# A mixture-of-experts layer and a two-way selective scan: a softplus in two functions, another order of the first transfers, and half of the carry copies given to ScalarE

## The chip, the cores and the metric

One Trainium2 chip, one of its cores. The metric is the device time of one execution, in microseconds (us); the median over the runs is given. Engines are named as in the profile: PE is TensorE's matmul (PEld its weight load), DVE is VectorE, ACT is ScalarE, POOL is GpSimd, SP is SyncE, which here issues all transfers.

## What is computed

The input is 8 images of 96 channels by 4096 pixels. First layer, per pixel:

```python
logits = tokens @ router_w.T + router_b                  # 4 experts, the best 2 weighted by softmax
out   += gates[e] * (gelu(tokens @ fc1_w[e].T + fc1_b[e]) @ fc2_w[e].T + fc2_b[e])
x      = x + scale * out
```

Second layer, a selective scan over the 4096 pixels of each image, once forward and once backward, with 192 channels of 16 states each:

```python
xz = layernorm(x) @ W_in;  xr, z = split(xz)
xr = silu(causal_conv4(xr) + conv_b);  dbl = xr @ W_xproj
dt = softplus(dbl[:, :6] @ W_dt + b_dt);  Bm, Cm = dbl[:, 6:22], dbl[:, 22:38];  A = -exp(A_log)
h  = exp(dt * A) * h + (dt * xr) * Bm                    # per channel and state, in order of the pixels
y  = (sum over states of h * Cm + xr * D) * silu(z)
out = (y_forward @ W_out + y_backward @ W_out) * 0.5 + x
```

## The kernel before

**Tiling.** The scan of an image is cut into 8 chunks of 512 pixels. One chunk in one direction is a *body*; there are 16 bodies for an image (8 forward, then 8 backward, called reverse here) and 128 in all, made in pairs (even, odd). The 192 x 16 = 3072 rows of state are 24 tiles of 128 rows (`NT`), in 6 *batches* of 4 tiles (`NB`, `BATCH`), numbered s = 0 to 5. Batches 0 and 1 are called low (`LOW = 2`), their dt and dt*x come from the 64 low channels; batches 2 to 5 are high.

**What one body n does, engine by engine.** The position i = 0 to 23 in the loops of ScalarE and VectorE is the tile.

- ScalarE (`body` of `act`, L1136 to L1195): at each i `exp_dA` writes exp(dt*A) of tile i+2 into a ring of 3 PSUM banks (`LEAD = 2`, `RING = 3`), so it waits for the scan of tile i-1 (L1076). Between these it does the odd jobs in a fixed order: `seed_x` (L1003, at i = 0 of even bodies, puts x into the bank in which the experts' output is summed), the softplus of the next body (`softplus_start`, `copy_bc`, `softplus_log`, L1046 to L1060, at i = 0 to 3), `copy_b`, `evacuate` and `seed` for y, `copy_x2` (i = 6), the layer norm, three gelus with a table load on each side (i = 11), three or four silus with a table load on each side (i = 19).
- VectorE (L1396 to L1414): `make_dt` (L1330, adds max(x, 0) to the softplus's logarithm) at i = 4 for the low channels and at i = 6 for the high ones, one `tensor_tensor_scan` for each tile (L1361), `times_b` for a high batch (L1345) ahead of tiles 7, 11, 15 and 19, three gatings of the experts' hidden layer (L1325), and in reverse bodies two `gate_y` (L1366).
- GpSimd (L1479 to L1494): `times_x` (dt*x, L1439) for the next body, `times_b` (L1458) for its two low batches, and for each batch of this body `times_c` (L1461): it waits for the batch's last scan, copies the last column of its four tiles to `carry` (L1465, 128x4, the start of the next chunk's scan), waits for this copy, and multiplies the batch by C in place (L1467).
- TensorE sums each batch over the states (`sum_states`, L781), and does the experts and projections of coming chunks in a fixed order (L864 to L930). In an even body this order is: the experts' first three outputs (L726), the sums of batches 4 and 5 of the body before, the other three outputs and the bias (L730), which `copy_x2` waits for.
- SyncE (L585 to L627): dt and dt*x (tile `S`), B and C go to DRAM and come back replicated over the partitions (`store_low`, `load_low`, `store_bc`, `load_b`, `load_c`, `store_high`, `load_high`). SyncE is one in-order queue of waits and transfers.

The batch's buffer in `X` is one of five slots, so VectorE's `times_b` for a batch waits until an earlier batch in that slot has been multiplied by C on GpSimd and summed on TensorE (`summed_before`, L60). Batch 5's `times_b` (i = 19) needs the sum of batch 2 of the same body.

**The prologue** does the router for all images, six pieces of the experts (j = 0 to 5) and the first softplus: at j = 4 (`AT_D0`) ScalarE runs the softplus, VectorE `make_dt` after its six gatings (L1391), GpSimd `times_x`, `normalise(4)` (L1431) and then the first two `times_b` (L1458), SyncE `store_x2`, `store_bc`, `load_b`, `load_c`, `store_low`, `load_low`, `store_high`, `load_high` (L539 to L548).

All order is written out by hand; semaphores count completed steps (`s_scan`, `s_carry`, `s_sp`, `s_sum` and so on).

Of the kernel before, what the change touches and what calls it, by code (L numbers as in the profile page):

```python
# [10 lines left out]
CH = 512  # L11
# [8 lines left out]
BODIES = 2 * NCH  # L20
LN_EPS = 1e-5


# [203 lines left out]
def moe_mamba(nc, A):  # L227
# [3 lines left out]
    with ctx:  # L231
# [138 lines left out]
        s_scan = sem("h_ready")  # L370
        s_carry = sem("carry_ready")
        s_hc = sem("hC_ready")
        s_sum = sem("y_summed")
# [18 lines left out]

        block = ctx.enter_context(nc.Block())


# [17 lines left out]
        def _(sp):  # L413
# [125 lines left out]
            for j in range(LAST):  # L539
                store_x2(0, j, j, PROLOGUE.by[f"p{j}"])  # L540
                if j == AT_D0:
                    store_bc(0, 0)
                    load_b(0, 0)
                    load_c(0)
                    store_low(0, 0)
                    load_low(0, 0)
                    store_high(0, 0)
                    load_high(0, 0)  # L548
# [391 lines left out]
        def _(act):  # L940
# [100 lines left out]


            LOG = (S[:, 0, :], S[0:DR, 2, :])
            ROWS_OF = (P, DR)

            def softplus_start(k, u, b):  # L1046

                act.wait_ge((s_shi, s_slo)[k], b * 32 + 32)
                A_(LOG[k], begin(u, f"D{k}")[0:ROWS_OF[k], :], ACT.Abs).then_inc(s_sp[k], 1)
                act.wait_ge(s_sp[k], b * 3 + 1)  # L1050
                A_(LOG[k], LOG[k], ACT.Exp, scale=-1.0).then_inc(s_sp[k], 1)

            def softplus_log(k, b):
                act.wait_ge(s_sp[k], b * 3 + 2)
                A_(LOG[k], LOG[k], ACT.Ln, bias=1.0).then_inc(s_sp[k], 1)

# [13 lines left out]
            def exp_dA(n, i, par):  # L1070

                if i == 0:
                    act.wait_ge(s_lo, n * 64 + 64)
                if i == LOW * BATCH:
                    act.wait_ge(s_hi, n * 64 + 64)
                act.wait_ge(s_scan, n * NT + (i - RING + 1 + 8))  # L1076
                _, group = tile(i)
                dt = lo[:, group - HIGH, :] if i < LOW * BATCH else hi[:, par, group, :]
                A_(p_a[i % RING][:, :], dt, ACT.Exp, scale=amat[:, column(i):column(i) + 1]).then_inc(s_exp, 1)  # L1079

            def seed(n, low, par):
# [54 lines left out]
            def body(img, q, rev, odd, last, before, pc, u, even, ahead):  # L1136
# [4 lines left out]
                for i in range(NT):  # L1141
# [5 lines left out]
                    if i == 0:  # L1147
                        if second:
                            seed_x(u, pc)
                        softplus_start(1, u, n + 1)  # L1150
                    if i == 1:
                        copy_bc(u, n + 1)
                        softplus_log(1, n + 1)
                    if i == 2:
                        softplus_start(0, u, n + 1)
                    if i == 3:
                        softplus_log(0, n + 1)
# [38 lines left out]

            bodies(body)
            act.wait_ge(s_tail, 1)
            A_(xf[:, :], p_b[0:C, :], ACT.Copy).then_inc(s_tail, 1)
# [3 lines left out]
        def _(dve):  # L1203
# [126 lines left out]
            def make_dt(k, u, b):  # L1330

                dve.wait_ge(s_sp[k], b * 3 + 3)
                free(u, f"D{k}", V.scalar_tensor_tensor(LOG[k], p_w[u.at[f"D{k}"][0]][0:ROWS_OF[k], :], 0.0, LOG[k],
                                                        op0=ALU.max, op1=ALU.add))

# [12 lines left out]
            def scan(n, i, rev, par, head):  # L1348
                s, j = divmod(i, BATCH)
                if j == 0:  # L1350
# [4 lines left out]
                    if not head:  # L1355
                        dve.wait_ge(s_carry, n * NB + (s + 2 - NB))
                dve.wait_ge(s_exp, n * NT + (i + 1))
# [16 lines left out]
            for j in range(FIRST):  # L1374
# [3 lines left out]
                for i in ROUTED[j]:  # L1378
                    add_logits(i, by[f"r{i}"])
                for m in range(HT):  # L1380
                    gate_hidden(m, u)
                if j == 0:
# [7 lines left out]
                if j == AT_D0:  # L1390
                    for k in (1, 0):  # L1391
                        make_dt(k, by["d0"], 0)
                    gates(2, 1, IMGS)
                    dve.sem_inc(s_ready, 1)

            def body(img, q, rev, odd, last, before, pc, u, even, ahead):  # L1396
# [4 lines left out]
                for i in range(NT):  # L1401
                    if i == 4:
                        make_dt(1, u, n + 1)
                    if i == 6:
                        make_dt(0, u, n + 1)
                        if fin:
# [14 lines left out]
        def _(pool):  # L1421
            G = nc.gpsimd
            pool.sem_inc(s_hc, 1)
            pool.sem_inc(s_xn, 1)
            pool.sem_inc(s_carry, 1)
            G.memset(wr[:, :], 0.0).then_inc(s_wr, 1)
# [34 lines left out]
            def times_c(n, s, par, rev):  # L1461
                if s == 0:
                    pool.wait_ge(s_c, n * 64 + 64)
                pool.wait_ge(s_scan, n * NT + (BATCH * (s + 1) + 8))
                G.tensor_copy(carry[:, BATCH * s:BATCH * s + BATCH], X[:, slot(par, s), :, 0 if rev else CH - 1]).then_inc(s_carry, 1)  # L1465
                pool.wait_ge(s_carry, n * NB + (s + 2))
                G.tensor_tensor(batch(par, s), batch(par, s), quads(cR, par, s), ALU.mult).then_inc(s_hc, 1)  # L1467


            for j in range(LAST):  # L1470
                if j == AT_D0:
                    for k in (1, 0):
                        times_x(k, PROLOGUE.by["d0"], 0)
                normalise(j)
                if j == AT_D0:
                    for s in range(LOW):
                        times_b(0, s, 0)

            def body(img, q, rev, odd, last, before, pc, u, even, ahead):  # L1479
# [69 lines left out]
```

## Time and profile before

| what | value |
|---|---|
| median of 3 runs | 5707.55 us (5702.18 to 5709.67) |
| the profiled execution, its own time | 5689.39 us |
| its span, from first to last instruction | 5687.6 us |
| busy share PE / DVE / ACT / POOL | 79% / 92% / 78% / 90% |
| granted TensorE clock, mean | 0.821 |
| DMA | 954.68 MB, mean 168 GB/s, queue q1 busy 70.4% of 16 engines' span |

The profiled execution is 18 us below the median of the unprofiled ones, so differences are worked out inside the profile and then taken from the median. VectorE and GpSimd are both busy nine tenths of the time from the start of the first body (at about 218 us) to the end; no engine is full. So the busy shares alone don't say what an instruction is worth, and the waits between the engines have to be read.

### The profile page before, as it was taken

What the parts mean: (1) busy time and instruction counts of PE and PEld (TensorE: products, weight loads), DVE (VectorE), ACT (ScalarE), POOL (GpSimd) and SP (SyncE); (2) the same over time, 40 slices, a digit from 0 to 9 for tenths busy, and PEclk for the clock granted to TensorE, in tenths of its full rate; (3) what the DMA queues carried; (4) which work ended last, traced back from release to release, by engine and by line L of the source; (5) the groups of instructions that cost most, each with busy time, mean ns of one, the idle gap of its engine ahead of it and who ended that gap; (6) DMA issues with size and microseconds to landing.
All of it is one profiled execution on the core that took longest, in us unless ns stands there. A gap on an engine that the chain in (4) does not pass through costs nothing.

```text
span 5687.6 us, 47285 instructions
## 1 busy us (share of the span) xinstructions
PE 4485.6 (79%) x12946; PEld 1323.8 (23%) x12946; DVE 5245.5 (92%) x4449; ACT 4435.3 (78%) x6737; POOL 5145.4 (90%) x2121
## 2 busy tenths in 40 slices
PE   8777887778877888778887788777887788876676
PEld 3222222222222222222222222222222222221121
DVE  2699999999999999999999999999999999999998
ACT  3578888888888878878888888888888888887675
POOL 0499999999999999999999999999999999999998
PEclk8887887788887888888887788887888788887777
DMA  4476777677776777776777777676777777776776
GB/s 112 112 176 166 174 178 168 164 175 174 170 178 162 170 176 174 167 176 165 173 175 166 170 177 172 167 178 162 173 179 166 171 173 170 173 173 160 173 174 153
DMA packets 417569, 954.68 MB, mean 168 GB/s; under 512 B 56624, under 2 KB 56873, under 8 KB 382744
## 3 DMA queue, kind: packets, MB, share of 16 engines
q1 hardware_dynamic: 417304, 951.65, 70.4%
q8 instruction: 105, 1.72, 0.1%
q14 instruction: 160, 1.31, 0.1%
HBM read 770.08 MB, written 181.36 MB: 167 GB/s over the span
## 4 chain that ended last, share of the span: by engine, by line
POOL 27%; DVE 18%; PE 17%; ACT 14%; DMA 12%; issue 9%; SPq 2%; POOLq 0%; DVEq 0%; ACTq 0%
POOL X L1467 17%; DVE X L1361 13%; POOL X L1458 8%; PE ps L747 4%; DVE X L1345 4%; PE ps L726 4%; ACT ps L1079 4%; DMA bc_d<-bc 3%; PE ps L781 3%; DMA lo_d<-bc 2%; DMA lo<-lo_d 2%; DMA out<-xf 2%; DMA hi_d<-S 2%; DMA xf<-x_d 1%; DVE hid L1325 1%
## 5 line engine op out<-in xcount | busy, mean ns | idle before, releaser
L1467 POOL TENSOR_TENSOR X<-X,cR 128x2048 f32<-128x2048 f32 x768 | 3477.8, 4528 | 61.8
L1361 DVE TENSOR_TENSOR_SCAN X<-ps,carry,X 128x512 f32<-128x512 f32 x2688 | 3262.6, 1263 | 137.4 <-ACT ps L1079 136.3
L1079 ACT ACTIVATE ps<-hi,amat 128x512 f32<-128x512 f32 x2048 | 1377.3, 682 | 672.9 <-DVE X L1361 668.8
L781 PE MATMUL ps<-X,red 128*32 128x512 f32 x6144 | 911.1, 671 | 486.8 <-POOL X L1467 486.2
L1458 POOL TENSOR_TENSOR X<-lo,bR 128x2048 f32<-128x2048 f32 x258 | 1167.8, 4527 | 68.9 <-DMA lo<-lo_d 68.2
L1345 DVE TENSOR_TENSOR X<-hi,ps 128x2048 f32<-128x2048 f32 x512 | 1159.8, 2265 | 49.1 <-PE ps L781 49.0
L747 PE MATMUL ps<-win,w_u 97*128 97x512 f32 (+1 forms) x2080 | 1159.3, 710 | 2.9 <-ACT xr L1034 0.9
L1079 ACT ACTIVATE ps<-lo,amat 128x512 f32<-128x512 f32 x1026 | 687.3, 677 | 121.5 <-DVE X L1361 104.3
L762 PE MATMUL ps<-xr,wd 128*96 128x512 f32 (+1 forms) x520 | 432.1, 928 | 276.0 <-ACT xr L1034 218.9
L747 PEld LDWEIGHTS ps<-win,w_u 97*128 97x128 f32 (+1 forms) x2080 | 390.0, 198 | 693.5 <-issue 690.5
L1361 DVE TENSOR_TENSOR_SCAN X<-ps,X 128x512 f32<-128x512 f32 x384 | 445.5, 1205 | 47.0 <-ACT ps L1079 36.5
L726 PE MATMUL ps<-hid,w 128*96 128x512 f32 x768 | 410.1, 672 | 63.8 <-ACT ps L1008 60.9
L672 PE MATMUL ps<-xp,w 96*128 96x512 f32 x696 | 413.3, 705 | 6.6 <-ACT gT L959 4.1
L781 PEld LDWEIGHTS ps<-X,red 128*32 128x32 f32 x6144 | 130.1, 113 | 1181.9 <-POOL X L1467 629.4
L763 PE MATMUL ps<-xr,wd 65*96 65x512 f32 (+1 forms) x520 | 390.9, 846 | 0.0
L1325 DVE TENSOR_TENSOR hid<-ps,hid 128x512 f32<-128x512 f32 x384 | 256.5, 670 | 84.9 <-PE ps L717 84.7
L1465 POOL COPY carry<-X 128x4 f32<-128x4 f32 x768 | 143.6, 187 | 204.5 <-DVE X L1361 204.1
L955 ACT ACT_TABLE_LOAD x249 | 319.5, 1283 | 4.5
L1067 ACT ACTIVATE ps<-bR 128x512 f32<-128x512 f32 x512 | 298.1, 582 | 0.0
L752 PE MATMUL ps<-win,w_g 97*128 97x512 f32 x256 | 164.0, 727 | 134.6 <-ACT xr L1034 134.6
L964 ACT ACTIVATE hid<-ps,b 128x512 f32<-128x512 f32 x384 | 240.3, 685 | 20.9 <-PE ps L676 11.2
L1431 POOL TENSOR_TENSOR xnp<-xc,sq 96x512 f32<-96x512 f32 x64 | 81.3, 1270 | 185.7 <-ACT sq L1027 185.7
(125 smaller groups left out, 3969.2 us busy)
## 6 DMA issues: line engine op xcount, KB each, us to landing
hi<-hi_d SPq DMA_DIRECT2D x516, 512.0 KB, 8.2
bR<-bc_d SPq DMA_DIRECT2D x516, 256.0 KB, 4.6
cR<-bc_d SPq DMA_DIRECT2D x516, 256.0 KB, 7.3
lo<-lo_d SPq DMA_DIRECT2D x516, 256.0 KB, 4.6
hi_d<-S SPq DMA_DIRECT2D x258, 256.0 KB, 8.3
y_d<-yf SPq DMA_DIRECT2D x128, 256.0 KB, 10.4
yb<-y_d SPq DMA_DIRECT2D x112, 256.0 KB, 9.9
win<-xn_d SPq DMA_DIRECT2D x130, 195.1 KB
```

What stands on the lines that cost most here:

```text
L672: ready(u, f"H{m}", mm(begin(u, f"H{m}")[:, :], w1[:, P * m:P * m + P], xp[:, :], start=True, stop=True))
L726: mm(p_all[u.at["Y2"][0]][0:C, :], w2[:, m, :], hid[:, m, :], start=False, stop=False, skip_group_check=True)
L747: last = mm(out[0:m, :], w_u[:, t, a:a + m], win[:, par, at:at + CH], start=(t == 0), stop=(t == TAPS - 1))
L762: mm(out[0:m, :], w_d[0][:, a:a + m], xr[0][:, par, :], start=True, stop=False)
L763: ready(u, name, mm(out[0:m, :], w_d[1][:, a:a + m], xr[1][0:DR + 1, par, :], start=False, stop=True))
L781: last = mm(p_y[GRP * j:GRP * j + GRP, :], red[:, :], X[:, slot(par, s), j, :], start=False, stop=(s in (LOW - 1, NB - 1)), skip_group_che ...
L955: nc.scalar.preload_act_table_set("natural_log_exp_and_others")
L1079: A_(p_a[i % RING][:, :], dt, ACT.Exp, scale=amat[:, column(i):column(i) + 1]).then_inc(s_exp, 1)
L1345: V.tensor_tensor(X[:, slot(par, s), :, :], hi[:, par, HIGH:2 * HIGH, :], p_b[:, :].unsqueeze(1).to_broadcast([P, BATCH, CH]), ALU.mult).t ...
L1361: V.tensor_tensor_scan(h, a, h, 0.0 if head else carry[:, i:i + 1], ALU.mult, ALU.add).then_inc(s_scan, 1)
L1458: G.tensor_tensor(batch(par, s), lo[:, LOW:2 * LOW, :].unsqueeze(1).to_broadcast([P, 2, 2, CH]), quads(bR, par, s), ALU.mult).then_inc(s_b ...
L1467: G.tensor_tensor(batch(par, s), batch(par, s), quads(cR, par, s), ALU.mult).then_inc(s_hc, 1)
```

## The change

Three edits, which are made together:

1. *Softplus.* ScalarE took Abs, Exp(-|x|), Ln(1 + ...), and VectorE added max(x, 0). Now ScalarE takes Exp(x) and Ln(1 + ...), and VectorE takes max(min(log, 17.5), x) in the same one instruction. ScalarE's softplus steps and VectorE's `make_dt` stand one tile earlier or more.
2. *Carries.* For batches 0, 3 and 5 ScalarE makes the copy into `carry`, in place of GpSimd: batch 0 at i = 4, batch 3 at i = 16, batch 5 at i = 0 of the next body, behind `exp_dA(2)`, `seed_x` and the first Exp of the softplus. GpSimd waits for ScalarE's semaphore ahead of these batches' `times_c`, and VectorE ahead of the next chunk's scans.
3. *Prologue.* SyncE sends and loads the low rows ahead of `store_x2(4)` and `load_c`; GpSimd does the first two `times_b` ahead of `normalise(4)`; VectorE does `make_dt` between its gatings at j = 4.

```diff
+SURE = 17.5
...
+        BY_SCALAR = (0, 3, NB - 1)
+        BY_POOL = tuple(s for s in range(NB) if s not in BY_SCALAR)
+
+        def carry_of(par, s, rev):
+
+            return carry[:, BATCH * s:BATCH * s + BATCH], X[:, slot(par, s), :, 0 if rev else CH - 1]
+
+        def carries_kept(n, s):
+
+            if s in BY_SCALAR:
+                return s_ca, n * len(BY_SCALAR) + BY_SCALAR.index(s) + 1
+            return s_carry, n * len(BY_POOL) + BY_POOL.index(s) + 1
...
             for j in range(LAST):
-                store_x2(0, j, j, PROLOGUE.by[f"p{j}"])
                 if j == AT_D0:
                     store_bc(0, 0)
                     load_b(0, 0)
-                    load_c(0)
                     store_low(0, 0)
                     load_low(0, 0)
+                store_x2(0, j, j, PROLOGUE.by[f"p{j}"])
+                if j == AT_D0:
+                    load_c(0)
                     store_high(0, 0)
                     load_high(0, 0)
...
             def softplus_start(k, u, b):
 
                 act.wait_ge((s_shi, s_slo)[k], b * 32 + 32)
-                A_(LOG[k], begin(u, f"D{k}")[0:ROWS_OF[k], :], ACT.Abs).then_inc(s_sp[k], 1)
-                act.wait_ge(s_sp[k], b * 3 + 1)
-                A_(LOG[k], LOG[k], ACT.Exp, scale=-1.0).then_inc(s_sp[k], 1)
+                A_(LOG[k], begin(u, f"D{k}")[0:ROWS_OF[k], :], ACT.Exp).then_inc(s_sp[k], 1)
 
             def softplus_log(k, b):
-                act.wait_ge(s_sp[k], b * 3 + 2)
+                act.wait_ge(s_sp[k], b * 2 + 1)
                 A_(LOG[k], LOG[k], ACT.Ln, bias=1.0).then_inc(s_sp[k], 1)
...
+            def keep_carry(n, s, par, rev):
+
+                act.wait_ge(s_scan, n * NT + (BATCH * (s + 1) + 8))
+                A_(*carry_of(par, s, rev), ACT.Copy).then_inc(s_ca, 1)
...
                         if second:
                             seed_x(u, pc)
                         softplus_start(1, u, n + 1)
+                    if i == 0 and before is not None:
+                        keep_carry(n - 1, NB - 1, nxt, before)
+                    if i in (4, 16):
+                        keep_carry(n, i // BATCH - 1, par, rev)
+                    if i == 0:
+                        softplus_log(1, n + 1)
                     if i == 1:
                         copy_bc(u, n + 1)
-                        softplus_log(1, n + 1)
+                        softplus_start(0, u, n + 1)
                     if i == 2:
-                        softplus_start(0, u, n + 1)
-                    if i == 3:
                         softplus_log(0, n + 1)
...
             def make_dt(k, u, b):
 
-                dve.wait_ge(s_sp[k], b * 3 + 3)
-                free(u, f"D{k}", V.scalar_tensor_tensor(LOG[k], p_w[u.at[f"D{k}"][0]][0:ROWS_OF[k], :], 0.0, LOG[k],
-                                                        op0=ALU.max, op1=ALU.add))
+                dve.wait_ge(s_sp[k], b * 2 + 2)
+                free(u, f"D{k}", V.scalar_tensor_tensor(LOG[k], LOG[k], SURE, p_w[u.at[f"D{k}"][0]][0:ROWS_OF[k], :],
+                                                        op0=ALU.min, op1=ALU.max))
...
                     if not head:
-                        dve.wait_ge(s_carry, n * NB + (s + 2 - NB))
+                        semaphore, value = carries_kept(n - 1, s)
+                        dve.wait_ge(semaphore, value)
...
                 for m in range(HT):
+                    if j == AT_D0 and m in (1, 3):
+                        make_dt(int(m == 1), by["d0"], 0)
                     gate_hidden(m, u)
...
                 if j == AT_D0:
-                    for k in (1, 0):
-                        make_dt(k, by["d0"], 0)
                     gates(2, 1, IMGS)
...
-                    if i == 4:
+                    if i == 3:
                         make_dt(1, u, n + 1)
+                    if i == 5:
+                        make_dt(0, u, n + 1)
                     if i == 6:
-                        make_dt(0, u, n + 1)
                         if fin:
                             gate_y(n - 1, False, nxt)
...
-                pool.wait_ge(s_scan, n * NT + (BATCH * (s + 1) + 8))
-                G.tensor_copy(carry[:, BATCH * s:BATCH * s + BATCH], X[:, slot(par, s), :, 0 if rev else CH - 1]).then_inc(s_carry, 1)
-                pool.wait_ge(s_carry, n * NB + (s + 2))
+                if s in BY_POOL:
+                    pool.wait_ge(s_scan, n * NT + (BATCH * (s + 1) + 8))
+                    G.tensor_copy(*carry_of(par, s, rev)).then_inc(s_carry, 1)
+                semaphore, value = carries_kept(n, s)
+                pool.wait_ge(semaphore, value)
                 G.tensor_tensor(batch(par, s), batch(par, s), quads(cR, par, s), ALU.mult).then_inc(s_hc, 1)
...
                     for k in (1, 0):
                         times_x(k, PROLOGUE.by["d0"], 0)
-                normalise(j)
                 if j == AT_D0:
                     for s in range(LOW):
                         times_b(0, s, 0)
+                normalise(j)
```

## Rows read from the trace of the kernel before

**Rows 1.** The page, its first part: busy us, share of the span, instructions.

```profile
PE 4485.6 (79%) x12946; PEld 1323.8 (23%) x12946; DVE 5245.5 (92%) x4449; ACT 4435.3 (78%) x6737; POOL 5145.4 (90%) x2121
```

**Rows 2.** The costliest groups: line, engine, operation, out<-in, count | busy us, mean ns | idle before.

```profile
L1467 POOL TENSOR_TENSOR X<-X,cR 128x2048 f32<-128x2048 f32 x768 | 3477.8, 4528 | 61.8
L1361 DVE TENSOR_TENSOR_SCAN X<-ps,carry,X 128x512 f32<-128x512 f32 x2688 | 3262.6, 1263 | 137.4 <-ACT ps L1079 136.3
...
L1465 POOL COPY carry<-X 128x4 f32<-128x4 f32 x768 | 143.6, 187 | 204.5 <-DVE X L1361 204.1
```

**Rows 3.** Who waited for whom: us in total, times, the longest.

```profile
DVE X L1361 <- ACT ps L1079: 172.8, 192, 6.0
...
DVE X L1345 <- PE ps L781: 49.0, 44, 3.6
```

**Rows 4.** Stretches: image 4's forward bodies, then its reverse bodies; busy us of each engine.

```profile
2957.06:3293.87 336.81, 261.24 (x756) 75.74 (x748) 322.10 (x267) 276.16 (x419) 320.51 (x133) 0.79 0.71 169
3293.87:3639.11 345.24, 284.84 (x828) 85.01 (x828) 329.21 (x280) 278.78 (x426) 321.15 (x134) 0.86 0.72 173
```

**Rows 5.** GpSimd in order of time, forward: an even body's third batch, the odd body's second.

```profile
3055.97 0.19 POOL L1465 COPY carry<-X 128x4 f32<-128x4 f32 x1 [2.42 <-DVE X L1361]
...
3092.59 4.53 POOL L1467 TENSOR_TENSOR X<-X,cR 128x2048 f32<-128x2048 f32 x1
```

**Rows 6.** The chain of waits in the same stretch, pieces in order of time.

```profile
3109.43 1.04 PE ps L781 x8
...
3138.88 0.19 POOL carry L1465
```

**Rows 7.** VectorE in order of time, forward: the three stalls of a pair of bodies.

```profile
3042.25 1.28 DVE L1361 TENSOR_TENSOR_SCAN X<-ps,carry,X 128x512 f32<-128x512 f32 x1 [0.27 <-ACT ps L1079]
...
3060.46 1.28 DVE L1361 TENSOR_TENSOR_SCAN X<-ps,carry,X 128x512 f32<-128x512 f32 x1 [1.30 <-ACT ps L1079]
...
3110.57 2.29 DVE L1345 TENSOR_TENSOR X<-hi,ps 128x2048 f32<-128x2048 f32 x1 [0.77 <-PE ps L781]
```

**Rows 8.** The start of an even forward body: GpSimd's sixth batch, ScalarE's seed, TensorE's sum.

```profile
3119.41 0.58 ACT L1008 ACTIVATE ps<-xp 96x512 f32<-96x512 f32 x1
...
3121.07 4.53 POOL L1467 TENSOR_TENSOR X<-X,cR 128x2048 f32<-128x2048 f32 x1
...
3125.66 1.06 PE L781 MATMUL ps<-X,red 128*32 128x512 f32 x8 [1.74 <-POOL X L1467]
```

**Rows 9.** ScalarE's groups by shape: the high rows' Abs, and its smallest operation.

```profile
L1049 ACT ACTIVATE S<-ps 128x512 f32<-128x512 f32 x129 | 77.0, 597 | 3.1
...
L1120 ACT ACTIVATE amat<-amat 128x24 f32<-128x24 f32 x1 | 0.2, 207 | 0.0
```

**Rows 10.** Reverse bodies: VectorE behind gelus and silus, GpSimd's sixth batch, ScalarE's seed.

```profile
3396.79 1.28 DVE L1361 TENSOR_TENSOR_SCAN X<-ps,carry,X 128x512 f32<-128x512 f32 x1 [0.83 <-ACT ps L1079]
...
3413.69 7.16 DVE L1361 TENSOR_TENSOR_SCAN X<-ps,carry,X 128x512 f32<-128x512 f32 x6 [1.80 <-ACT ps L1079]
...
3459.88 0.58 ACT L1008 ACTIVATE ps<-xp 96x512 f32<-96x512 f32 x1
...
3460.08 4.55 POOL L1467 TENSOR_TENSOR X<-X,cR 128x2048 f32<-128x2048 f32 x1
```

**Rows 11.** The prologue's end: VectorE, GpSimd's first batch, SyncE's queue.

```profile
189.66 1.27 DVE L1333 SCALAR_TENSOR_TENSOR S<-ps,S 64x512 f32<-64x512 f32 x2
...
206.51 1.29 DVE L1325 TENSOR_TENSOR hid<-ps,hid 128x512 f32<-128x512 f32 x2 [0.17 <-PE ps L717]
...
218.06 4.57 DVE L1361 TENSOR_TENSOR_SCAN X<-ps,X 128x512 f32<-128x512 f32 x4 [10.26 <-POOL X L1458]
...
213.52 8.98 POOL L1458 TENSOR_TENSOR X<-lo,bR 128x2048 f32<-128x2048 f32 x2 [8.85 <-DMA lo<-lo_d]
...
198.80 0.60 SPq L486 DMA_DIRECT2D lo_d<-bc  x1
...
206.61 1.75 SPq L516 DMA_DIRECT2D lo<-lo_d  x4
```

More of the change, by code:

```diff
@@ L371, in moe_mamba @@
         s_carry = sem("carry_ready")
+        s_ca = sem("carry_kept_by_scalar")
         s_hc = sem("hC_ready")
@@ L1197, in _ @@
             bodies(body)
+            keep_carry(IMGS * BODIES - 1, NB - 1, 1, 1)
             act.wait_ge(s_tail, 1)
@@ L1424, in _ @@
             pool.sem_inc(s_xn, 1)
-            pool.sem_inc(s_carry, 1)
             G.memset(wr[:, :], 0.0).then_inc(s_wr, 1)
```

## The prediction

> **What bounds the kernel now.** I began with the busy shares [rows 1]: DVE 92%, POOL 90%, ACT and PE near 78%. No engine is full, so the period of a body is set by rings of waits. The costliest groups [rows 2] show what the change touches: GpSimd's 768 carry copies take 187 ns each, and GpSimd starts the multiplication 0.27 us after the copy began, so a copy costs 0.27 us of GpSimd's time. The waits [rows 3] show where VectorE, the fullest engine, loses time: 172.8 us behind ScalarE's exponentials, 49.0 us behind TensorE's sums. The stretches of image 4 [rows 4] give a bound. Over its 8 forward bodies VectorE is busy 322.10 of 336.81 us, over its 8 reverse ones 329.21 of 345.24. So it idles 14.7 and 16.0 us, 30.7 for an image and some 245 us for eight. No rearrangement that leaves VectorE's work as it is (this one does) can bring more than that from the bodies. GpSimd is busy 320.5 and 321.2 us of the same stretches.
>
> Then the lists in order of time, to see which waits end last. Forward, a pair of bodies has three VectorE stalls [rows 7]. *Stall a* (0.27 us, tile 5 of an even body): ScalarE is late with its exponentials because the seed and six softplus operations stand among them. *Stall b* (1.30, tile 14, even): ScalarE comes late out of its gelus. *Stall c* (0.77 here, before tile 19, odd): the sum of batch 2 is late. Stall c closes a ring. GpSimd waits 2.42 us for a scan and starts the even body's third batch at 3055.97, works without a gap to the end of the odd body's second batch at 3092.59 + 4.53 = 3097.12 [rows 5], TensorE needs until 3110.47 for that sum, the projections and the next sum [rows 6], VectorE starts at 3110.57 [rows 7], and GpSimd's next third batch waits for it until 3138.88 [rows 6]. That is a ring of 82.9 us in which everything counts, GpSimd's copies too. Stall b has another cause: TensorE waits 1.74 us for GpSimd's batch 5 [rows 8] before it can finish the experts' output, on which ScalarE's later work (copy, layer norm, gelus) hangs. Here GpSimd started batch 5 only 1.66 us after ScalarE's seed.
>
> In reverse VectorE stalls behind gelus (0.83) and behind the silu block at tile 22 (1.80) [rows 10]. The silu block starts from a scan, holds two table loads and up to four silus, and nothing of the change is in it.
>
> **The change, part by part.**
>
> *Softplus.* Two of six ScalarE operations in a body go, 0.6 us each [rows 9], and the scaled Exp becomes the plain one, which reads PSUM where the Abs did. VectorE's two operations keep shape and operands, so I cost them at nothing. Their move by a tile costs VectorE nothing if the logarithms are there: the low one is done by some 2.7 us after the scan that starts the body's third exponential (exponential 0.67, seed, Exp, copy, Ln), and three scans at a little under 1.2 us ahead of it take 3.5. Stall a, 0.3 us in even bodies, should go. Unless a later stall takes it back: the even body's tile 14 is tied to the seed, which doesn't move. In odd bodies this stretch had no stall, so there the shorter ScalarE queue gives nothing. The softplus therefore matters less by its 1.2 us of ScalarE time than by the 0.3 in front of GpSimd's third batch, which in an even forward body waits for tile 11.
>
> *Carries.* GpSimd loses three copies in a body, 3 x 0.27 = 0.81 us. ScalarE gains three. A 128x4 copy does not occur there; below it is nothing, above it the 207 ns of the 128x24 operation [rows 9], the nearest in size, and I take 0.2. Batches 0 and 3 are copied right behind an exponential that waited for the same scan (i = 4 waits for tile 3, i = 16 for tile 15), so ScalarE waits no longer than before and nothing queues behind a new wait. But GpSimd now gets the carry at one exponential plus one copy, 0.65 + 0.2, after the scan, where its own copy took 0.27. Where GpSimd arrives late that is hidden. At batch 0 it arrives late by more than this, and it gains the full 0.27. At batch 3 of an even body it arrives about when ScalarE is done, and I give it 0.06. Batch 5 is the delicate one. ScalarE copies it behind the seed and the first Exp: 0.58 and 0.6 less the overlap, then the copy, so in even bodies GpSimd can start no earlier than about 1.4 us after the seed began. In [rows 8] it started at 1.66 and gains 0.27; in [rows 10] at 0.20 and would lose 1.2. In odd bodies there is no seed and GpSimd starts later than that anyway.
>
> Now the ring of 82.9 us forward: on GpSimd it loses 0.06 + 0.27 + 0.27 = 0.6 (bounds: 0.81 if no ScalarE copy is late, 0 if each takes what it gives), and 0.3 of stall a. Stall b's chain loses what batch 5 arrives earlier, from 0 to 0.8; I take 0.4, since the floor of 1.4 cuts off about half. Both rings run through the same VectorE, so the gain of a pair is between the smaller (0.4) and their sum (1.3). I take the sum, 1.3: what stall a and b give lets GpSimd's third batch start earlier and so shortens the ring of stall c as well. Over 32 forward pairs that is 42 us; bounds 13 and, if GpSimd's full 0.81 and the full 0.8 come through, 32 x (0.81 + 0.3 + 0.8) = 61.
>
> The Trainium skill (ScalarE: Activation LUTs, "What ACT_TABLE_LOAD costs") gives an operation without pointer operands 186 ns plus 0.833 ns for an element, of which some 93 ns overlap with the next: by that the 128x24 operation takes 206 ns, where the trace has 207 [rows 9], and a 128x4 copy would hold ScalarE 0.1 us, the floor behind the seed would be 1.3, and the forward sum would grow by about 3 us.
>
> *Reverse.* 32 pairs. Stall a is gone but gelus' 0.83 behind it take nearly all of it. The silus' stalls stay. GpSimd idles more here (24.1 of 345.2 us against 16.3 of 336.8 forward [rows 4]), so its relief is worth little: VectorE's waits on sums before `times_b` are 49.0 us in all [rows 3], stall c at 0.77 in 32 pairs is 25 of them, and some 0.5 a pair in reverse may hang on it. Against that stands batch 5 of odd bodies, whose start moves from 0.2 after the seed [rows 10] to 1.4. I take a gain of 0.3 a pair, 10 us; bounds: a gain of 0.9 (0.5 and the 0.3 of stall a, with GpSimd's help for the gelus), a loss of 0.6.
>
> *Prologue.* VectorE's first scan starts at 218.06 after 10.26 us of waiting for GpSimd, which waited 8.85 us for the low rows [rows 11]. With `make_dt` inside the gatings, dt is ready about 5 us earlier than 189.66 (it passes five and three gatings, of 0.65 us each at the least, by the two in 1.29 us [rows 11], and VectorE waited for TensorE between them). `store_low` goes in front of four transfers of C, and no longer behind `store_x2(4)`. Before, its second transfer was issued at 198.80 and the load at 206.61, 7.8 us later, and GpSimd started 6.9 us after that. I put the store near 188 and the load near 194, GpSimd's first batch at 200. Then VectorE isn't free before 206.51 + 1.29 = 207.8, plus about a microsecond by which its two operations delay the gatings (TensorE's experts, ScalarE and the j = 5 gatings all hang on these). So the first scan is at 209, 9 us earlier, and late next is VectorE itself. `normalise(4)` now waits behind two batches, until about 209 in place of 203.4; SyncE's `store_xn(4)` and behind it the first body's window, piece, B and low transfers come 6 us earlier in place of 9, and GpSimd's second pair of low batches waits longer by that. I take 7; bounds 2 and 12. `load_c` is pushed back about 2 us and isn't needed before the first `times_c`; the high rows are needed 8 scans after the start and shift with it.
>
> The sum: 42 + 10 + 7 = 59 us in the profiled execution of 5689.39. From the median: 5707.55 - 59 = 5649. Differences are assumed the same for both.
>
> **Rivals.**
>
> *Absorbed.* VectorE's stalls behind gelus and silus have parts that hang on ScalarE's own chain (table loads, seed), and stall b and c may swap: what c loses b gains. Then only the prologue and a few microseconds of stall c are left, 0 to 20 us, about 5697. For: 192 of VectorE's waits are on ScalarE, and only 44 on TensorE's sums [rows 3]. Against: TensorE's 1.74 us behind batch 5 [rows 8].
>
> *Slower: batch 5 waits for ScalarE.* The copy behind seed and Exp holds GpSimd to about 2.0 us after the last scan (exponential 0.65, seed and Exp 1.1, copy 0.2), in every passage from an odd to an even body. Where GpSimd comes at 0.2 [rows 10] it starts 1.2 later, its sum comes later, and with it the experts' output, the gelus and tile 14. It decides from the point at which GpSimd reaches batch 5 less than 1.4 us after the seed in most pairs, forward too (a GpSimd that is faster by 0.8 gets there sooner, so it is self-made). At 0.6 us in each of 64 pairs less the prologue's 7, and nothing gained in the rings: +31, 5739; in the reverse pairs alone, +12, 5720. Against: in [rows 8] GpSimd comes 0.3 us after that point, and it has 2.42 us to spare later in the even body [rows 5].
>
> *Both stalls fall.* With batch 5 at its floor everywhere, stalls a, b and c could shrink by 2.5 us of the 3.7 that VectorE idles in a forward pair (14.7 / 4, [rows 4]): 80 us, with reverse and prologue 97 to 115, so 5600.
>
> *Not what it says.* The prologue's load of the low rows may be held by the transfers of B rather than by its place in the queue, and gain 2 in place of 7; that shifts any case by 5.
>
> **From cases to numbers.** Forecast (a gain of 25 to 90): 0.60. Absorbed: 0.17. Both fall (over 90): 0.13. Slower: 0.10. A measurement of this kernel can tell 0.2%, 11 us, from no change. Faster by more than that: the forecast, both fall and a third of the absorbed, 0.79; within it: most of the rest of the absorbed, 0.12; slower: 0.09. The range goes from the far case's 5600 to 5704, which takes in nearly all of the absorbed and leaves out the slower case and the end of the far one.
>
> **What would show it.** GpSimd's busy time falls by 384 copies, some 72 us in the table of groups, and its waits at L1467 behind ScalarE appear, mostly at batch 5 of odd bodies; ScalarE's rises by 384 copies of 0.2 (77) and falls by 258 Abs (151). The first scan is at 209, the low load is issued near 194. Stall a is absent; stalls b and c shrink to about 0.9 and 0.3; the silu stall at tile 22 stays at 1 to 1.8. A forward image half takes 5 us less than 336.8, a reverse half 1 us less. I am wrong if stall b is as long as before or longer while c is gone, if GpSimd waits over a microsecond for ScalarE at batch 5 and TensorE's sum behind it is later relative to the seed, or if the prologue's first scan stands at 214 or later.

## The result, and the profile after

The changed kernel takes 5684.72 us (median of 12 runs, 5661.98 to 5694.54), the kernel before in the same comparison 5701.72 (12 runs, 5694.36 to 5715.38). The ratio is 0.9966 [0.9956, 0.9977]: 13 to 25 us faster, about 19 (the two medians are 17.0 apart), where 59 were forecast and a median of 5649.

The two profiled executions can't show that difference by their totals. The one of before (5689.39) lies 12 us below its median here, the one of after (5688.73, span 5686.9) 4 us above its own. What follows reads counts, waits and single chains from them, and leaves the time to the runs.

The page's first part, after, against [rows 1]:

```profile
PE 4461.4 (78%) x12946; PEld 1313.2 (23%) x12946; DVE 5250.7 (92%) x4449; ACT 4314.0 (76%) x6863; POOL 5083.4 (89%) x1737
```

The work did what the change says: GpSimd has 384 instructions and 62.0 us less, ScalarE 121.3 us less though it has 126 instructions more. The groups, against [rows 2, 3] (the last line is from the list that keeps shapes apart):

```profile
L1497 POOL TENSOR_TENSOR X<-X,cR 128x2048 f32<-128x2048 f32 x768 | 3473.6, 4527 | 64.3 <-ACT carry L1101 32.1
...
L1486 POOL TENSOR_TENSOR X<-lo,bR 128x2048 f32<-128x2048 f32 x258 | 1168.4, 4529 | 127.0 <-DMA lo<-lo_d 126.1
...
L1494 POOL COPY carry<-X 128x4 f32<-128x4 f32 x384 | 71.9, 187 | 212.4 <-DVE X L1389 211.6
...
L1101 ACT ACTIVATE carry<-X 128x4 f32<-128x4 f32 x384 | 74.4, 194 | 0.5 <-DVE X L1389 0.5
```

A carry copy costs ScalarE 194 ns, as taken (0.2). But look at the right-hand side: GpSimd now idles 126.1 us in front of the first product of the low rows. The waits of after (us in total, times, longest):

```profile
DVE X L1389 <- ACT ps L1096: 192.0, 165, 3.8
...
POOL X L1486 <- DMA lo<-lo_d: 126.1, 93, 11.7
ACT yf L1111 <- PE ps L799: 118.3, 59, 6.8
ACT x2p L1012 <- PE ps L748: 114.5, 41, 17.1
...
POOL X L1497 <- ACT carry L1101: 32.1, 55, 1.6
...
DVE X L1372 <- PE ps L799: 30.1, 33, 2.2
```

and the same lines of before, which were not among [rows 3]:

```profile
ACT x2p L994 <- PE ps L730: 98.6, 40, 17.0
...
POOL X L1458 <- DMA lo<-lo_d: 68.2, 64, 8.8
ACT yf L1089 <- PE ps L781: 53.3, 31, 9.0
```

This is an account of where GpSimd's relief went. 384 copies at 0.27 us from start to start are 104 us. Its wait for the low rows grew by 126.1 - 68.2 = 57.9, and 32.1 of waiting for ScalarE's copies is new: 90 of the 104 came back as waits. Part of ScalarE's relief went the same way: its waits for TensorE's sums and output grew by 65.0 and 15.9 us. VectorE's wait for ScalarE's exponentials rose from 172.8 to 192.0, that for TensorE's sums fell from 49.0 to 30.1: the one grew by what the other lost.

So the halves of image 4 hardly moved (columns as in [rows 4]): 336.44 against 336.81 forward, 346.89 against 345.24 in reverse.

```profile
2951.14:3287.58 336.44, 251.12 (x744) 73.09 (x748) 320.48 (x265) 266.59 (x422) 316.38 (x109) 0.82 0.72 170
3287.58:3634.47 346.89, 290.17 (x836) 85.46 (x828) 330.36 (x281) 272.43 (x437) 317.28 (x110) 0.85 0.73 172
```

What GpSimd waits for is read from the chain of waits of after, in a body of image 5 (start, us, what; releases, most issues and times of a few hundredths left out):

```profile
3674.34 0.60 ACT bc L1077
...
3674.96 7.63 DMA bc_d<-bc
...
3682.60 0.30 SPq L520
...
3684.34 0.45 SPq L502
...
3684.83 5.17 DMA lo_d<-bc
...
3691.38 5.57 DMA lo<-lo_d
...
3697.02 4.54 POOL X L1486
3701.55 4.48 POOL X L1497
3706.03 4.46 POOL X L1486
...
3710.70 9.04 POOL X L1497 x2
...
3719.79 1.06 PE ps L799 x8
```

ScalarE copies B and C; their store needs 7.63 us to land. SyncE's `load_b` waits for that landing, and `store_low` stands behind it in the queue. Its rows are ready when GpSimd has made dt*x for the low channels:

```profile
3679.26 1.26 POOL L1467 TENSOR_TENSOR bc<-S,xr 64x512 f32<-64x512 f32 x1
```

So they are ready at 3680.52 and issued at 3684.34, 3.8 us later; over all bodies the median is 5.1 us. Then the low rows go out (5.17) and back (5.57), and only then can GpSimd form the first product. Its batches run without a gap behind it, TensorE's sum comes from the last, and the experts, the layer norm and the gelus hang on that sum. The chain begins at i = 1 of a body, where the change leaves ScalarE's copy of B and C. If a faster GpSimd arrives at the product earlier, it waits longer; before it waited there 64 times, after 93 times. In all, SyncE waits for the landing of B and C 960.6 us:

```profile
SPq L520 <- DMA bc_d<-bc: 960.6, 129, 9.4
```

### The profile page after: what moved, and what is told of

It is laid out like the page before. It is cut to its first block, busy times and chain, and to the rows that moved or that the text cites. A ratio compares the mean times of both kernels' runs of the same rounds, so it can differ in the third digit from the quotient of the medians.

```text
span 5686.9 us, 47026 instructions
## 1 busy us (share of the span) xinstructions
PE 4461.4 (78%) x12946; PEld 1313.2 (23%) x12946; DVE 5250.7 (92%) x4449; ACT 4314.0 (76%) x6863; POOL 5083.4 (89%) x1737
## 4 chain that ended last, share of the span: by engine, by line
DVE 22%; DMA 18%; POOL 18%; PE 16%; ACT 13%; issue 9%; SPq 4%; POOLq 0%; DVEq 0%; ACTq 0%
DVE X L1389 15%; POOL X L1497 12%; DMA bc_d<-bc 5%; POOL X L1486 5%; DVE X L1372 4%; PE ps L765 3%; PE ps L744 3%; ACT ps L1096 3%; DMA lo_d<-bc 3%; DMA out<-xf 3%; DMA hi_d<-S 3%; DMA lo<-lo_d 2%; PE ps L799 2%; DMA xf<-x_d 2%; ACT hid L982 1%
## 5 line engine op out<-in xcount | busy, mean ns | idle before, releaser
L1497 POOL TENSOR_TENSOR X<-X,cR 128x2048 f32<-128x2048 f32 x768 | 3473.6, 4527 | 64.3 <-ACT carry L1101 32.1
L1486 POOL TENSOR_TENSOR X<-lo,bR 128x2048 f32<-128x2048 f32 x258 | 1168.4, 4529 | 127.0 <-DMA lo<-lo_d 126.1
L1372 DVE TENSOR_TENSOR X<-hi,ps 128x2048 f32<-128x2048 f32 x512 | 1158.3, 2262 | 35.4 <-PE ps L799 30.1
L765 PE MATMUL ps<-win,w_u 97*128 97x512 f32 (+1 forms) x2080 | 1144.4, 702 | 3.4 <-ACT xr L1052 0.9
L744 PE MATMUL ps<-hid,w 128*96 128x512 f32 x768 | 394.0, 649 | 32.5 <-ACT ps L1026 29.1
L1494 POOL COPY carry<-X 128x4 f32<-128x4 f32 x384 | 71.9, 187 | 212.4 <-DVE X L1389 211.6
L780 PEld LDWEIGHTS ps<-xr,wd 128*96 128x96 f32 (+1 forms) x520 | 124.1, 264 | 563.2 <-ACT xr L1052 305.0
```

The lines of the kernel that those rows point to most:

```text
L744: mm(p_all[u.at["Y2"][0]][0:C, :], w2[:, m, :], hid[:, m, :], start=False, stop=False, skip_group_check=True)
L765: last = mm(out[0:m, :], w_u[:, t, a:a + m], win[:, par, at:at + CH], start=(t == 0), stop=(t == TAPS - 1))
L780: mm(out[0:m, :], w_d[0][:, a:a + m], xr[0][:, par, :], start=True, stop=False)
L1372: V.tensor_tensor(X[:, slot(par, s), :, :], hi[:, par, HIGH:2 * HIGH, :], p_b[:, :].unsqueeze(1).to_broadcast([P, BATCH, CH]), ALU.mult).t ...
L1486: G.tensor_tensor(batch(par, s), lo[:, LOW:2 * LOW, :].unsqueeze(1).to_broadcast([P, 2, 2, CH]), quads(bR, par, s), ALU.mult).then_inc(s_b ...
```

## The experiments

The ratios are to the kernel before. The runs were made in three groups of four kernels, each group on another chip and with its own runs of the kernel before: softplus, carries, prologue and the exchange; then the exchange in the kernel before, no carries, batch 5 early and the guard; then the last four repeats and variants. Absolute times are compared within a group.

**The three parts alone, on the kernel before.** *Softplus* (its diff as in the change, `softplus_*` and `make_dt`, moved by a tile, carries and prologue as before):

```
-                A_(LOG[k], begin(u, f"D{k}")[0:ROWS_OF[k], :], ACT.Abs).then_inc(s_sp[k], 1)
-                act.wait_ge(s_sp[k], b * 3 + 1)
-                A_(LOG[k], LOG[k], ACT.Exp, scale=-1.0).then_inc(s_sp[k], 1)
+                A_(LOG[k], begin(u, f"D{k}")[0:ROWS_OF[k], :], ACT.Exp).then_inc(s_sp[k], 1)
```

> The softplus edit alone (two functions, one tile earlier), carries and prologue as before. Theory R (the round trip of the low rows through DRAM, from the copy of B and C to the landing, now sets GpSimd's pace): faster by 5 to 10 us, since the copy of B and C stands no earlier in ScalarE's order, and GpSimd's waits for the low rows stay near 70 us in sum or rise a little. Theory S (ScalarE's copy for batch 5, behind the seed, eats what the other parts bring): this alone gives most of what was hoped, 15 to 30 us.

Measured 0.9994 [0.9983, 1.0004], 3 us: no sure difference, and not theory S's 15 to 30. *Carries* (`keep_carry` of batches 0 and 3 as below; batch 5's stands behind the seed and the Abs of the old softplus, and GpSimd and VectorE wait as in the change):

```
+                    if i in (4, 16):
+                        keep_carry(n, i // BATCH - 1, par, rev)
```

> The carries alone: ScalarE keeps batches 0, 3 and 5, batch 5 behind the seed and one softplus operation as in the changed kernel; old softplus, old prologue. Theory R: within 5 us of the kernel before, GpSimd's wait for the low rows rises from 68 toward 100 us or more, because GpSimd comes earlier to a transfer that is not earlier. Theory S: slower by 5 to 20 us, with batch 5 starting 1.3 us after the seed in most even bodies.

Measured 0.9991 [0.9979, 1.0002]: not slower, as theory S had it. GpSimd's wait for the low rows rose from 68.2 to 85.7 us, less than toward 100 as theory R had it, and its wait for ScalarE's copies was 58.2. So by themselves the carries lost more of their 104 us to ScalarE's copies than to the low rows. *Prologue* (SyncE's, GpSimd's and VectorE's reordering):

```
-                store_x2(0, j, j, PROLOGUE.by[f"p{j}"])
                 if j == AT_D0:
                     store_bc(0, 0)
                     load_b(0, 0)
-                    load_c(0)
                     store_low(0, 0)
                     load_low(0, 0)
+                store_x2(0, j, j, PROLOGUE.by[f"p{j}"])
+                if j == AT_D0:
+                    load_c(0)
                     store_high(0, 0)
                     load_high(0, 0)
```

> The three prologue edits alone. The changed kernel's trace has the first scan only 1.4 us earlier but the second body 5.5 us earlier. Both theories: 5 us faster, 0 to 8; the stretched cast and subtraction of the gates on VectorE (4.8 and 5.3 us) appear here too, beside GpSimd's first two batches.

Measured 0.9982 [0.9972, 0.9992], 10 us, a little more than the 0 to 8 expected; the stretched operations did not appear. The first scan comes 11.1 us after the start of the gate's second cast (193.07), where the kernel before has 20.5 between the same two (197.59 and 218.06): 9.4 us won within the prologue. The three parts sum to 0.33% and together give 0.34%, with an error of some 0.1% on each, so nothing shows here that they help or hinder each other. The bodies' two parts, for which 52 us were forecast, give 3 to 5 us each at their middle values, neither surely different from nothing.

**The low rows' place in SyncE's queue.** If the store of the low rows is held up behind the load of B, which waits for the store of B and C (called the hold below), another order takes it away. The changed kernel, with two steps of each body exchanged:

```
+                store_low(n + 1, nxt)
                 load_b(n + 1, nxt)
-                store_low(n + 1, nxt)
```

> The changed kernel with one swap in SyncE's order of each body: the store of the low rows goes ahead of the load of B, which waits for B's store to land. Theory R: the low rows land up to 3 us earlier, GpSimd's wait for them falls from 126 to under 60 us, and the kernel is 15 to 60 us faster than the changed one. Theory S: the wait falls too, but the time moves by less than 8 us, since batch 5's place behind the seed stays.

Measured 0.9839 [0.982, 0.9857], and in the third group, as the same kernel again:

> The changed kernel with the swap once more, now on one chip with its three variants, since its ratio so far (0.984) came from another chip. 0.982 to 0.986 again.

0.9807 [0.9783, 0.9831], just outside what was expected. Against the change's own 0.9966 these are 72 and 91 us; 15 to 60 were expected. The two answers for one kernel are 0.3% apart, which is what a comparison across groups is worth here. SyncE's queue after (start, us, issue):

```profile
3674.96 0.30 SPq L508 DMA_DIRECT2D bc_d<-bc  x1
3682.60 1.70 SPq L520 DMA_DIRECT2D bR<-bc_d  x4
3684.34 0.45 SPq L502 DMA_DIRECT2D lo_d<-S  x1
...
3690.06 1.75 SPq L533 DMA_DIRECT2D lo<-lo_d  x4
```

and with the exchange (the second of the two, as in all that follows):

```profile
3619.82 0.30 SPq L508 DMA_DIRECT2D bc_d<-bc  x1
3624.58 0.45 SPq L502 DMA_DIRECT2D lo_d<-S  x1
...
3626.09 1.70 SPq L520 DMA_DIRECT2D bR<-bc_d  x4
3627.89 1.79 SPq L533 DMA_DIRECT2D lo<-lo_d  x4
```

From the store of B and C to the issue of the low load it is 15.1 us and 8.1; over all bodies the medians are 15.5 and 8.7. The load itself then takes longer (7.7 us to landing in place of 4.6, medians), so some 4 us are left. SyncE hardly waits for the landing of B and C now:

```profile
SPq L520 <- DMA bc_d<-bc: 131.0, 90, 8.0
```

The waits of this kernel, which answer to those of after one by one:

```profile
DVE X L1389 <- ACT ps L1096: 154.2, 137, 2.0
...
ACT yf L1111 <- PE ps L799: 61.5, 54, 5.0
POOL X L1497 <- ACT carry L1101: 59.0, 106, 1.6
...
POOL X L1486 <- DMA lo<-lo_d: 16.8, 2, 11.8
```

The wait for the low rows is left twice in the kernel, at its start. ScalarE's wait for sums is halved, VectorE's for ScalarE is 38 us shorter. And 27 us more now stand at ScalarE's carry copies: GpSimd, no longer held by the rows, waits more for ScalarE. The halves of image 4 take 330.23 and 344.13 us:

```profile
2906.59:3236.82 330.23, 244.01 (x744) 70.27 (x748) 319.66 (x265) 266.63 (x422) 316.35 (x110) 0.84 0.75 173
3236.82:3580.95 344.13, 288.15 (x836) 85.76 (x828) 328.70 (x280) 271.41 (x434) 317.48 (x109) 0.86 0.76 174
```

**Was the hold there before the change?** The same exchange, alone, in the kernel before:

> The kernel before with only SyncE's swap (low rows stored ahead of the load of B). If the low rows' round trip bound the kernel before already: faster by 30 to 80 us. If it became the bound only with the change: within 15 us of before.

Measured 0.9874 [0.9854, 0.9894]: 72 us from one exchanged pair of steps. GpSimd's wait falls from 68.2 us to:

```profile
POOL X L1458 <- DMA lo<-lo_d: 14.1, 2, 8.9
```

These 54 us are less than the 72, and the exchange brings other transfers forward too (in the two bodies shown above the load of C stands 16.9 us behind the store of B and C, and 9.9 with the exchange). ScalarE's wait for the residual (`xf`) falls from 51.7 to 23.4 us, and from 80.8 to 31.0 in the changed kernel. So the order of the queue is shown to be what cost the time; how much of it came by the low rows alone is not.

**What the parts are worth without the hold.** Exchange, softplus and prologue, but GpSimd keeps all carries:

> Swap, softplus and prologue, with all carries on GpSimd again. The kernel with everything and the swap took 5596. If ScalarE's copies are worth something once the transfer no longer binds: this is 20 to 45 us slower than that, 5615 to 5640. If batch 5's place behind the seed eats their gain: within 10 us of 5596.

Measured 0.9832 [0.9813, 0.9851], 5616.77 us against 5636.63 of the exchange alone in the same group. Against the whole change with the exchange it was run again:

> Swap, softplus and prologue, all carries on GpSimd. If the carries are worth something with the transfer out of the way: 0.2 to 0.6% above f1. If batch 5 behind the seed eats it: within 0.1% of f1, and above f2.

0.9855 [0.9832, 0.9878], 5618.29 against 5590.6: with the exchange the carries bring 28 us in this group, where without it they brought 5. (In the second group, between the kernel below and this, they bring 17.) Softplus and prologue together bring 20. Only two of the three carries at ScalarE (GpSimd makes batch 5's copy itself again):

```
-        BY_SCALAR = (0, 3, NB - 1)
+        BY_SCALAR = (0, 3)
```

> Swap, softplus, prologue, and ScalarE keeps batches 0 and 3 alone; batch 5 is GpSimd's own again. If batch 5's copy on ScalarE is a loss: below f1 by 0.1 to 0.3%, near f2. If it is a gain: between f1 and f3.

0.9821 [0.9797, 0.9845], 5597.14 us: batches 0 and 3 carry 21 of the 28; what batch 5 adds to that lies within the error.

**Batch 5 behind the seed.** The kernel with the exchange, ScalarE's copy of batch 5's carry ahead of `seed_x`:

```
+                    if i == 0 and before is not None:
+                        keep_carry(n - 1, NB - 1, nxt, before)
                     if i == 0:
                         if second:
                             seed_x(u, pc)
                         softplus_start(1, u, n + 1)
-                    if i == 0 and before is not None:
-                        keep_carry(n - 1, NB - 1, nxt, before)
```

> Everything and the swap, with ScalarE's copy for batch 5 ahead of the seed and the first Exp. If the floor of 1.27 us behind the seed, which the traces show in nearly all reverse pairs, still costs: 5 to 30 us faster than 5596, and GpSimd's wait for ScalarE falls from 57 us to under 15. If another chain ends at the same time: within 5 us of 5596.

0.9811 [0.9791, 0.983], 5599.6 us, in a group that lacks the kernel with the copy in its old place; GpSimd's wait for ScalarE fell to 27.8 us, not under 15. Beside that kernel, in the third group:

> The same with batch 5's copy ahead of the seed. If the copy's place still costs: 0.15 to 0.4% below f1. If other chains end at the same time: within 0.1% of it.

0.9812 [0.9788, 0.9836], 5594.84 against 5590.6: no difference. The place of this copy costs nothing that can be measured.

**The prologue's overlap.** In the profiled execution of after the prologue's gain is smaller. Its VectorE:

```profile
202.14 4.82 DVE L1337 CAST g<-sz 128x896 bf16<-128x896 f32 x1
207.00 5.28 DVE L1338 TENSOR_TENSOR g<-sz,g 128x896 bf16<-128x896 f32 x1
...
216.62 3.44 DVE L1389 TENSOR_TENSOR_SCAN X<-ps,X 128x512 f32<-128x512 f32 x3
```

The same in the prologue alone:

```profile
193.07 0.63 DVE L1311 CAST g<-sz 128x896 bf16<-128x896 f32 x1
193.73 1.09 DVE L1312 TENSOR_TENSOR g<-sz,g 128x896 bf16<-128x896 f32 x1
...
204.18 4.55 DVE L1362 TENSOR_TENSOR_SCAN X<-ps,X 128x512 f32<-128x512 f32 x4
```

In after the cast and the subtraction behind it run beside GpSimd's first two products:

```profile
201.56 9.76 POOL L1486 TENSOR_TENSOR X<-lo,bR 128x2048 f32<-128x2048 f32 x2 [11.69 <-DMA lo<-lo_d]
```

in the other they end before these start. I made GpSimd wait for the gates:

```
                 if j == AT_D0:
+                    pool.wait_ge(s_ready, 3)
                     for s in range(LOW):
                         times_b(0, s, 0)
```

> The changed kernel, with GpSimd's first two batches held until VectorE's gates are done. If the 4.8 and 5.3 us of the cast and the product were lost to GpSimd's batches running beside them: these fall back to 0.6 and 1.1, the first scan comes at about 209 in place of 216.6, and the kernel is 3 to 8 us faster than the changed one. If not, they stay long and the time is the same or longer.

Measured 0.9971 [0.9959, 0.9984], the change's own ratio, 5695.68 us against 5711.23. The cast and the subtraction took 0.63 and 1.09 us, and no gain came of it. All the other profiled executions with the new prologue have 11.1 us between cast and scan, without the guard too; so the overlap was seen in one execution out of ten, and it costs the median nothing that shows. Its wait for the low rows was 134.2 us, so that loss is there unchanged.

## Why the prediction missed the gain, and what of it held

**What held.** The direction, the range, and the counts: 384 copies of 0.194 us on ScalarE, half of the GpSimd copies gone. *The prologue* was forecast as a first scan 9 us earlier and 7 us in the sum; it was 9.4 us and 10 [4, 16] by itself. *Stall a* is absent, as the softplus step says (worked out over all forward bodies: 0.32 us in a pair before, none after). *Batch 5's floor* of about 1.4 us after the seed was measured at 1.27 in nearly all even reverse bodies. One of them, ScalarE:

```profile
3455.90 0.58 ACT L1026 ACTIVATE ps<-xp 96x512 f32<-96x512 f32 x1
3456.42 0.57 ACT L1068 ACTIVATE S<-ps 64x512 f32<-64x512 f32 x1
3456.89 0.20 ACT L1101 ACTIVATE carry<-X 128x4 f32<-128x4 f32 x1
```

and GpSimd:

```profile
3457.16 4.54 POOL L1497 TENSOR_TENSOR X<-X,cR 128x2048 f32<-128x2048 f32 x1 [1.01 <-ACT carry L1101]
```

The slower rival rested on this floor. The floor exists, and against the seed batch 5 ends later than before on average (forward 6.33 to 7.02 us, reverse 5.50 to 5.88). But ScalarE's copy of the experts' output, which hangs on it, starts only 0.05 us later in reverse (0.4 forward), and to take the floor away gave no time that could be measured. Of the signs of being wrong that the prediction named, the one of batch 5 was met in part: of 40 waits there 11 are over a microsecond. Another, a first scan at 214 or later, was met in the profiled execution (216.62), by the overlap told above.

**The step that failed: the forward sum, 42 us.** It took 1.3 us in a pair, stall a plus 0.6 of GpSimd's ring plus 0.4 of stall b's chain. Measured are 0.07: over all forward bodies VectorE idled 4.42 us in a pair before and 4.35 after (all these figures are from one profiled execution of each kernel). Stall a went, and stall c did shrink (1.24 to 0.68), but the idle time before tiles 8 to 10 of even bodies grew from 0.58 to 1.16, and stall b, the idle time just ahead of the scan of tile 14, stayed (1.18 to 1.19).

The prediction followed the ring of 82.9 us through a body in which GpSimd's low products happened not to wait, and so held that everything in it counts. A second ring passes through SyncE's queue and two trips to DRAM, and in about half of the bodies GpSimd waited for it. The line that names it, 68.2 us in 64 waits, was in the list of waits before the change, and I read it as harmless for its size. The exchange alone took it away and gave 72 us.

That ring explains about half of what was missing. In the second group the change is worth 16 us with the old order of the queue (5711.23 to 5695.68, the guarded kernel) and 37 with the new one in both kernels (5636.63 to 5599.6, batch 5's copy early); the ratios across groups, 0.9839 and 0.9807 against 0.9874, make the second figure 20 to 38. So about 20 of the missing 40 us were held back by the queue, with an error of more than 10. The rest of the 59 doesn't appear with the new order either. There VectorE's idle time in a forward pair is 3.24 us without the change and 2.74 with it, 0.5 in place of 1.3: stall a gone (0.32), c from 0.79 to 0.49, b the same (1.15 and 1.16). The 0.4 of stall b's chain never came. What took the rest of the 0.6 of GpSimd's ring was not isolated; GpSimd's 59.0 us behind ScalarE's copies stand there.

**The reverse sum, 10 us.** It was taken as 0.3 in a pair; VectorE's idle time there went from 3.95 to 4.17. With the new order of the queue in both kernels it goes from 3.66 to 3.49, a gain of 0.17, about half of the forecast.

**The rival that came near** is the absorbed one: the prologue and a few microseconds, 5697 forecast from that median, 19 us measured and 11 forecast. It named ScalarE's own chain and a swap of stalls b and c. The swap was another one: c fell, tiles 8 to 10 rose, and b did neither. ScalarE's own chain isn't excluded for stall b, which stood in every kernel. The queue was in no rival, so the nearness of its number is in part luck. The case in which the prologue's load is held by the transfers of B is excluded: the load was issued at 194.77, as forecast (near 194).

The best of these kernels is the change with the exchange, 0.9807 (5590.6 us); the copy ahead of the seed and two carries instead of three can't be told from it. It beats the change itself: their intervals, [0.9783, 0.9831] and [0.9956, 0.9977], lie far apart.

What stays open: stall b was 1.05 to 1.21 us in an even forward body in all fourteen kernels, with either order of the queue, and no run here moved it. What part of the 7.6 us of the store of B and C is queueing behind other traffic and what its own wasn't tried.

## What to carry to other kernels

When an engine is relieved, look first at what it already waits for, however small: a wait that occurs in half of the passes can be a second ring of nearly equal length, which takes back what the first one gives. Follow that wait back to the queue that issues the transfer. A transfer that is ready but stands behind another's wait can be cheap time: one exchanged pair of steps gave 72 us here, a change on four engines 19. A forecast that sums gains of several engines should name, for each, the next thing that arrives late, and take it from all passes, not from one. And a new explanation is a forecast too: it was tested here by removing the hold in both kernels, and it turned out to cover about half of the gap.

## What the hardware showed that I had not expected

How long a store takes to land isn't read from its size under this traffic (71% of the DMA engines' time). By the median from issue to landing the 64 KB of B and C need 8.0 us, each 128 KB of the low rows 5.1:

```profile
lo_d<-S SPq DMA_DIRECT2D x129, 128.0 KB, 5.1
...
bc_d<-bc SPq DMA_DIRECT2D x129, 64.0 KB, 8.0
```

With the exchange, where the low rows are issued ahead of the four loads of B and no longer behind them, the same store needs less than half:

```profile
lo_d<-S SPq DMA_DIRECT2D x129, 128.0 KB, 2.4
```

The Trainium skill (DMA: Bandwidth & Descriptors, "Anatomy of one DMA — SWDGE (gpsimd) path") puts, for transfers issued by GpSimd, a fixed part of some 2.0 us, most of it the wait for the write's receipt, beside bytes at 436 GB/s, and warns that it can be surprisingly long when the target is HBM. By that figure the 64 KB would be an estimated 2.2 us and the 128 KB 2.3. All transfers here are issued by SyncE; the trace has 7.63 in the chain above and a median of 8.0 for the one, 5.1 for the other, and only the 2.4 with the exchange comes near. Where they differ the measurement decides.

VectorE and GpSimd can hold each other up. In one execution the cast took 4.82 in place of 0.63 us and the subtraction 5.28 in place of 1.09 beside GpSimd's product with two inputs, which itself took 9.76 in place of 8.98 for two. VectorE's operations each last about as long as one of GpSimd's products (4.53). The Trainium skill (GPSIMD Engine Reference, "8. Key points") says that the two share their SBUF interfaces and contend where VectorE's instruction has two SBUF inputs or runs in a 2-port mode; for the subtraction, which has two, this trace agrees with its 5.28 us, and which mode the cast ran in no run here shows.
